# Flamingo block: batch 0 in blocks of 1536 and 512 rows around batch 1, and an opening of 12 tiles

### What does this kernel compute?

```python
h = jnp.tanh(txt_proj[:, None, :, :] + feat_proj[:, :, None, :] + b[None, None, :, :][..., 0, :])
rho = jnp.einsum('bftd,d->bft', h, w[:, 0])
rho = rho + (1.0 - qm)[:, None, :] * NEG
att = jax.nn.softmax(rho, axis=-1)
txt_h = jnp.einsum('bft,btd->bfd', att, textual_features)
w_s = jnp.tanh(jnp.einsum('bfd,od->bfo', txt_h, Wcw) + bcw)
b_s = jnp.tanh(jnp.einsum('bfd,od->bfo', txt_h, Wcb) + bcb)
return w_s * features + b_s
...
x = x + jnp.tanh(g_xattn[0]) * _L0_xattn_ref(_layernorm(x, axis=-1), ...)
x = x + jnp.tanh(g_ffn[0]) * _L0_ffn_ref(_layernorm(x, axis=-1), ...)   # gated, 8-bit fake quantisation
```

### Which lines change?

Batch 0 is done in 1536 rows first; its last 512 rows (tiles 12 to 15) come as the last stage, and batch 1 runs whole, with 2048 rows, between them. The units keep their 6144 columns. The opening handles 12 tiles: four in a first statistics group, eight in a second. The text is transposed and projected ahead of the tiles, 12 pieces are computed in three parts of 512 rows, the first straight from PSUM, and VectorE takes over the copies of tiles 8 to 11 and of the features. The tiles 12 to 15 are loaded, normalised and projected again in the second stage. The softmax of batch 0's first block has three parts and that of batch 1 four. The piece numbers of the weight jobs are set anew. The third to sixth pair of tiles is asked for only when the second has landed, and Ws ahead of W.

```diff
@@ -38,15 +38,20 @@
     STAGE = EC * T
     PIECES = 3 * STAGE
     PER_B, LAST = STAGE, 2 * STAGE
-    WIDTH = (S, S - 512, 512)
+    WIDTH = (S - 512, S, 512)
     SLOT, NSLOT = 3 * S, 3
     UNITS = []
-    for stage, sizes in enumerate(([3] * (STAGE // 3) + [STAGE % 3], [4] * (STAGE // 4), [12] * (STAGE // 12) + [4] * 2)):
+    for stage, sizes in enumerate(([4] * (STAGE // 4), [3] * (STAGE // 3) + [STAGE % 3], [12] * (STAGE // 12) + [4] * 2)):
         for n in sizes:
             UNITS.append((sum(u[1] for u in UNITS), n, WIDTH[stage]))
     assert sum(u[1] for u in UNITS) == PIECES
     UNIT_OF = [u for u, (_, n, _) in enumerate(UNITS) for _ in range(n)]
-    EARLY, FIRST = 9, 6
+    EARLY, FIRST = 12, 4
+    HEAD = BT - 4
+    PARTS = (3, 4)
+
+    def turn_of(i):
+        return i if i < HEAD else HEAD + i - BT if i >= BT else TILES - BT + i
     KG = -(-T // 32)
     Q4 = 4
     JT = 4
@@ -274,56 +282,65 @@
             before, n, old = UNITS[u - NSLOT]
             return before + min(n, -(-(p + 1 - first) * width // old))
 
-        MAX0_AT = {12 + 4 * i: i for i in range(BT)}
+        MAX0_AT = {EARLY + 4 * i: i for i in range(HEAD)}
         TEXT_AT = {8 + 8 * (e - 1): e for e in range(1, EC)}
         BIAS_AT = {later(at): e for at, e in TEXT_AT.items()}
         SPREAD_AT, CROW_AT, MASK_AT = 15, 27, 80
-        STATS_AT = {84 + 4 * i: i for i in range(BT)}
-        CHAIN_AT = {148 + 2 * k: k for k in range(2)}
-        NORM_AT = {172 + 6 * i: i for i in range(BT)}
+        CHAIN_AT = {148 + 2 * k: (2, BT, BT, k) for k in range(2)}
+        CHAIN_AT.update({470 + 2 * k: (3, HEAD, 4, k) for k in range(2)})
+        NORM_AT = {172 + 6 * i: BT + i for i in range(BT)}
+        NORM_AT.update({512 + 6 * i: HEAD + i for i in range(4)})
         MAX1_AT = {at + 2: i for at, i in NORM_AT.items()}
         COPY_AT = {later(at): i for at, i in NORM_AT.items()}
 
         FEATS, FEAT_AT = [], {}
         for ph in range(B * EC):
...
+            turns = {3: (-17, -9, 2), 5: (20, 30, 40, 50)}.get(ph, (10, 20, 30, 40))
+            for part in range(PARTS[ph // EC]):
                 if ph:
                     for k in range(EC):
                         FEAT_AT[(ph - 1) * T + turns[part] + 2 * k] = len(FEATS), k
                 FEATS.append((ph // EC, ph % EC, part, ph % 2, part * 512))
-        for k in range(2):
-            for i in range(EC):
-                FEAT_AT[(B * EC - 1) * T + 10 + 12 * k + 2 * i] = len(FEATS), i
-            FEATS.append((1, 2 + k, Q4 - 1, 0, k * 512))
-        LAST_FEAT = ((0, 3 * 512), (1, 3 * 512), (0, 0), (0, 512))
+        TAILF = len(FEATS)
+        for e in range(EC):
+            for k in range(EC):
+                FEAT_AT[548 + 12 * e + 2 * k] = len(FEATS), k
+            FEATS.append((0, e, 3, 0, e * 512))
 
         FEAT_COPY_AT = {max(later(at), T * (FEATS[f][1] - 1)): f
                         for at, (f, k) in FEAT_AT.items() if k == EC - 1}
+        assert len(FEAT_COPY_AT) == len(FEATS) - 3
+
+        def rows_needed(f):
         def feats_before(p):
             if p >= LAST:
...
         RHO_AT.update({LAST + 30 + 4 * k: (1, k) for k in range(KG)})
         TSCORE_AT = {PER_B + at: (0, c) for c, at in enumerate((18, 22, 40, 46))}
         TSCORE_AT.update({LAST + at: (1, c) for c, at in enumerate((46, 52, 100, 112))})
         SHIFT_AT = {PER_B + at: (0, c) for c, at in enumerate((32, 37, 54, 60))}
         SHIFT_AT.update({LAST + at: (1, c) for c, at in enumerate((84, 96, 140, 152))})
         EXP_AFTER = {UNIT_OF[at] + 1: f for at, f in SHIFT_AT.items()}
+        assert len(EXP_AFTER) == Q4 * B
-        ROWQ = (Q4, Q4 - 1)
-        MSTD_AT, SD_AT = 520, 530
+        ROWQ = PARTS
+        MSTD_AT, SD_AT = 545, 590
...
@@ -478,47 +496,48 @@
                 nc.scalar.activation(xnT[:, :, i * P:(i + 1) * P], bank(TB[i % 2]).rearrange("p (k c) -> p k c", k=EC),
                                      ACT.Identity).then_inc(xnT_ready, 1)
 
-            def copy_feat_first(part):
-                act.wait_ge(projected, part + 1)
-                nc.scalar.activation(feat[:, 0, part * 512:(part + 1) * 512], bank(FB[part % 2]), ACT.Identity)\
-                  .then_inc(feat_ready, 1)
-
             def early_tanh(part, t0, t1):
-
-                act.wait_ge(feat_ready, part + 1)
+                if part:
+                    act.wait_ge(feat_ready, 1 if part == 1 else 3)
+                else:
+                    act.wait_ge(projected, 1)
                 act.wait_ge(atxt_ready, 1)
                 cols = slice(part * 512, (part + 1) * 512)
                 for t in range(t0, t1):
-                    last = nc.scalar.activation(ring[:, t * S + part * 512:t * S + part * 512 + 512], feat[:, 0, cols], ACT.Tanh, bias=atxt[:, 0, t:t + 1])
-                    if part == Q4 - 1:
+                    last = nc.scalar.activation(early_rows[:, t, cols], feat[:, 0, cols] if part else bank(HEADB[0]),
+                                                ACT.Tanh, bias=atxt[:, 0, t:t + 1])
+                    if part == 2:
                         last.then_inc(early_done, 1)
-
-            for i in range(4):
-                copy_first(i)
+                if part == 0 and t1 == EARLY:
+                    last.then_inc(head_read, 1)
+
+            def summed_tanh(part, t0, t1, sums):
+                act.wait_ge(early_sums, sums)
+                block = early_rows[:, t0:t1, part * 512:(part + 1) * 512]
+                last = nc.scalar.activation(block, block, ACT.Tanh)
+                if part == 2:
+                    last.then_inc(early_done, t1 - t0)
+
             act.wait_ge(txt_transposed, 1)
             for h in range(2):
                 last = nc.scalar.activation(txtT[:, 2 * h:2 * h + 2, :],
                                             bank(h)[:, 0:2 * B * T].rearrange("p (k n) -> p k n", k=2), ACT.Identity)
             last.then_inc(txt_copied, 1)
-            copy_feat_first(0)
             act.wait_ge(txt_projected, 1)
+            act.wait_ge(cols_ready, 1)
             nc.scalar.activation(atxt[:, 0, :], bank(AB[0])[:, 0:B * T], ACT.Identity, bias=bcol[:, 0:1])\
               .then_inc(atxt_ready, 1)
+            for i in range(4):
+                copy_first(i)
+            early_tanh(0, 0, 5)
             for i in range(4, 8):
                 copy_first(i)
-            early_tanh(0, 0, FIRST)
-            copy_feat_first(1)
-            for i in range(8, 12):
-                copy_first(i)
-            early_tanh(1, 0, FIRST)
-            copy_feat_first(2)
+            early_tanh(0, 5, EARLY)
+            early_tanh(1, 0, 9)
+            summed_tanh(1, 9, EARLY, 3)
             early_tanh(2, 0, FIRST)
-            held = ring[:, FIRST * S:EARLY * S].rearrange("p (t r) -> p t r", t=EARLY - FIRST)
-            act.wait_ge(half_sums, EARLY - FIRST)
-            nc.scalar.activation(held[:, :, 0:S // 2], held[:, :, 0:S // 2], ACT.Tanh)
-            early_tanh(Q4 - 1, 0, FIRST)
-            act.wait_ge(half_sums, 2 * (EARLY - FIRST))
-            nc.scalar.activation(held[:, :, S // 2:S], held[:, :, S // 2:S], ACT.Tanh).then_inc(early_done, EARLY - FIRST)
+            summed_tanh(2, FIRST, 8, 3 + 4)
+            summed_tanh(2, 8, EARLY, 3 + 8)
 
             act.wait_ge(scal_in, 96)
             nc.scalar.activation(tg[:, :], scal[:, 0:2], ACT.Tanh)
@@ -692,30 +713,38 @@
                 v.tensor_scalar(atxt[:, e, :], bank(AB[e])[:, 0:B * T],
                                 bcol[:, e:e + 1], None, ALU.add).then_inc(atxt_ready, 1)
 
-            first_stats(0, 2, 0)
-            first_stats(2, 4, 1)
-            first_stats(4, 6, 2)
-            first_stats(6, BT // 2, 3)
-            for i in range(12, BT):
+            def copy_head(i):
                 dve.wait_ge(xnT_ready, i)
                 dve.wait_ge(xn_transposed, i + 1)
                 v.tensor_copy(xnT[:, :, i * P:(i + 1) * P], bank(TB[i % 2]).rearrange("p (k c) -> p k c", k=EC))\
                  .then_inc(xnT_ready, 1)
 
-            def half_sum(half):
-                rows = slice(half * S // 2, (half + 1) * S // 2)
-                for t in range(FIRST, EARLY):
-                    v.tensor_scalar(ring[:, t * S:(t + 1) * S][:, rows], feat[:, 0, rows], atxt[:, 0, t:t + 1], None,
-                                    ALU.add).then_inc(half_sums, 1)
-
+            def feat_head(part):
+                dve.wait_ge(projected, part + 1)
+                move(feat[:, 0, part * 512:(part + 1) * 512], bank(HEADB[part])).then_inc(feat_ready, 1)
+
+            def early_sum(part, t0, t1):
+                rows = slice(part * 512, (part + 1) * 512)
+                dve.wait_ge(feat_ready, 1 if part == 1 else 3)
+                for t in range(t0, t1):
+                    v.tensor_scalar(early_rows[:, t, rows], feat[:, 0, rows], atxt[:, 0, t:t + 1], None,
+                                    ALU.add).then_inc(early_sums, 1)
+
+            first_stats(0, 2, 0)
+            first_norm(0, 4, 0)
```

(193 more changed lines are left out.)

### What did one profiled run look like?

The page is one execution under the profiler, slowest core; times in us unless marked ns, Lnnn a source line. Parts: engine busy times, 40 slices in busy tenths (PEclk is TensorE's granted clock), DMA queues, the critical chain, the costliest instruction groups (busy, mean ns, idle before and its releaser), DMA issues.

```text
span 1361.7 us, 17105 instructions
## 1 busy us (share of the span) xinstructions
PE 1120.5 (82%) x7029; PEld 358.1 (26%) x7051; DVE 1171.2 (86%) x1684; ACT 1243.7 (91%) x452; POOL 13.7 (1%) x32
## 2 busy tenths in 40 slices
PE   7897678788777887689798798797667689999998
PEld 5321112111122221122122122121111145444443
DVE  7988899988999998788989888777899958888776
ACT  5999999999999999999999999999999966555695
POOL 4000000000000000000000000000000000000000
PEclk9999899999888999899999999999998899999999
DMA  6000011100111001000000100000000004723195
GB/s 226 1 16 10 22 54 55 54 9 8 39 39 39 17 16 37 1 0 1 1 22 22 45 1 1 0 0 0 1 1 0 1 7 142 223 77 93 55 374 199
DMA packets 45106, 65.13 MB, mean 48 GB/s; under 512 B 19003, under 2 KB 21067, under 8 KB 45029
## 3 DMA queue, kind: packets, MB, share of 16 engines
q1 hardware_dynamic: 44128, 63.72, 14.4%
q10 hardware_dynamic: 197, 0.32, 0.1%
q0 software_dynamic: 704, 0.01, 0.0%
HBM read 46.20 MB, written 14.16 MB: 44 GB/s over the span
## 4 chain that ended last, share of the span: by engine, by line
ACT 78%; PE 19%; DVE 2%; issue 1%; DMA 0%; SPq 0%; DVEq 0%
ACT big L537 77%; PE ps L1257 10%; PE ps L1274 6%; PE ps L1056 1%; PE ps L1123 1%; PE ps L1234 0%; PE ps L1069 0%; ACT big L478 0%; PE ps L1045 0%; DMA wgu<-in_x_dram 0%; DVE big L1000 0%; ACT big L492 0%; ACT big L530 0%; ACT big L521 0%; DVE big L708 0%
## 5 line engine op out<-in xcount | busy, mean ns | idle before, releaser
L537 ACT ACTIVATE big<-big 128x6144 f32<-128x6144 f32 x204 | 1056.8, 5308 | 0.0
L743 DVE TENSOR_SCALAR big<-big,atxt 128x1536 f32<-128x1536 f32 (+2 forms) x915 | 795.1, 922 | 121.1 <-PE ps L1118 116.0
L1118 PE MATMUL ps<-big,wslide 128*32 128x512 f32 x4312 | 608.1, 621 | 184.3 <-ACT big L537 181.8
L1118 PEld LDWEIGHTS ps<-big,wslide 128*32 128x32 f32 x4312 | 131.9, 112 | 602.1 <-ACT big L537 308.8
L1257 PE MATMUL ps<-aux,wgu 128*128 128x512 bf16 x666 | 146.0, 379 | 0.7
L1056 PE MATMUL ps<-big,aux 128*128 128x512 f32 x256 | 141.6, 643 | 1.5 <-ACT big L478 1.2
L1123 PE MATMUL ps<-big,wslide 128*32 128x512 f32 x616 | 91.5, 713 | 38.6 <-ACT big L537 38.6
L582 ACT ACTIVATE aux<-ps,sgux 128x512 f32<-128x512 f32 x88 | 60.4, 688 | 68.8 <-PE ps L1257 65.0
L1257 PEld LDWEIGHTS ps<-aux,wgu 128*128 128x128 bf16 x680 | 66.5, 98 | 80.0
L1000 DVE SCALAR_TENSOR_TENSOR big<-ps,sgux,aux 128x512 f32<-128x512 f32 x88 | 66.0, 750 | 17.6 <-PE ps L1257 13.2
L1274 PE MATMUL ps<-wd,wgu 128*128 128x512 bf16 x344 | 75.6, 379 | 0.4
(11 more groups left out here) (165 smaller groups left out, 404.2 us busy)
## 6 DMA issues: line engine op xcount, KB each, us to landing
aux<-in_x_dram SPq DMA_DIRECT2D x96, 256.0 KB, 2.8
out_dram<-aux SPq DMA_DIRECT2D x32, 256.0 KB, 3.3
hidden_spill<-big SPq DMA_DIRECT2D x6, 768.0 KB, 4.3
big<-hidden_spill SPq DMA_DIRECT2D x6, 768.0 KB, 6.1
wgu<-in_x_dram SPq DMA_DIRECT2D x11, 256.0 KB, 7.3
aux<-in_L_ffn_w_gate_dram SPq DMA_DIRECT2D x11, 256.0 KB, 2.6
aux<-in_L_ffn_w_up_dram SPq DMA_DIRECT2D x11, 256.0 KB, 3.0
aux<-in_L_ffn_w_down_dram SPq DMA_DIRECT2D x4, 704.0 KB, 4.0
```

What stands on the lines that cost most here:

```text
L537: nc.scalar.activation(unit, unit, ACT.Tanh).then_inc(tanh_done, 1)
L743: v.tensor_scalar(ring[:, place(p)], src, atxt[:, e, bt * T + t:bt * T + t + 1], None, ALU.add).then_inc(sums_ready, 1)
L1118: last = mm(bank(k)[32 * part:32 * part + 32, :], wslide[:, e, 31 - g:63 - g], unit[:, part * 512:(part + 1) * 512], start=(e == 0 and g = ...
```

### What were the times without the change?

| what | value |
|---|---|
| time, median of 3 runs | 1362.88 us (1362.62 to 1363.34) |
| profiled execution, span | 1361.7 us |
| ScalarE busy | 1243.7 us (91%) |
| VectorE busy | 1171.2 us (86%) |
| TensorE matmul busy | 1120.5 us (82%) |
| tanh of the units, line 537 | 204 times, 1056.8 us, 0.0 us idle before |
| chain that ended last | ScalarE 78% (line 537 alone 77%), TensorE 19%, VectorE 2% |
| start of the first unit of line 537 in the chain | 48.94 us |

### What was predicted before the run?

ScalarE's unbroken tanh run was taken as the bound; -4.7 us (start), +1.5 us (first stage) and +2.1 us (last stage) sum to -1.1 us. Forecast 1361.5 us, between 1357.5 and 1366.0 us.

### What happened to the run time?

Run time went up by 1.0%.

The changed kernel took 1377.35 us (median; 1374.91 to 1378.78) against 1362.99 us before in the same runs: a ratio of 1.0102, 95% interval 1.0090 to 1.0114. It is 14.4 us slower. Its profiled execution spans 1373.1 us, 11.4 us more than the one before.

The account below looks back on a forecast made before the run.

Parts of the forecast that it names:

- its sum of -1.1 us: Whole kernel: -4.7 us for the earlier start, +1.5 us for VectorE in the first stage, +2.1 us of tanh waits.
- no change as the likeliest: Whole kernel: chance 0.46 for the same time, against 0.37 for faster and 0.17 for slower.
- The step that failed: Run of tanh on ScalarE: only its start, and VectorE falling behind with the adds, can move its end.
- The term for the crowded first stage: First stage, about 400 us: VectorE's batch 1 work and eight weight jobs take nearly all its slack; about 1.5 us lost.
- The strongest way to the other side: First stage: VectorE overruns by 8 us, giving 1366 us; slower had chance 0.17.
- a start 4.7 us earlier: Opening: from the first projection at 18.96 us, tanh, copies and small work end near 44.2 us, against 48.94 us before.
- 2.1 us of new waits: Last, 512-row stage: four-part soft sums and smaller operations cost VectorE about 2.4 us more; some 2.1 us return as tanh waits.

### Why was the prediction wrong?

The prediction was 1361.5 us (1362.88 us and its sum of -1.1 us give 1361.8 us), at most 1366.0 us, with no change as the likeliest; measured were 1377.35 us, 14.4 us slower than before.

- Main cause. TensorE became too full in the first stage, and the tanh, which had no wait before, stands idle 12.3 us there. Scoring a piece costs TensorE about 0.92 us with three blocks of 512 rows as with four, for the matmuls of the blocks run side by side in quarters of the array: with a fourth matmul for every piece the kernel took 1377.74 us, as without it. So moving the 1536-row pieces to the front raised the scoring of one unit from 2.78 to 3.63 us. With one projection step (one of the four matmuls that project 512 rows) of 1.06 us every two pieces, two pieces cost about 2.9 us; by this estimate a unit of three pieces takes 4.4 us of the 5.2 us that its tanh lasts, a unit of four 5.8 us. Of the difference 0.85 us is scoring, and about 0.5 us comes from the helper work being numbered in pieces: two steps instead of one and a half fall to a unit. The average does not tell it: in the kernel before, the same units of four made up the second stage, with TensorE busy 85% (318.8 of 377 us, 583 to 960 us), and tanh did not wait; in the changed first stage it is 87% (350.7 of 402 us, 44 to 446 us). What is too full are the stretches with a step behind every second piece (50.00 of 50 us busy from 44 to 94 us). Spreading the same projection steps over more pieces brought 1365.50 us, 11.9 us back, with TensorE busy 89% of the same stretch; leaving out three of four steps of the first stage's projections brought 1365.86 us.
- The step that failed: the prediction held that, once tanh runs, only one thing can hold it up, "whether VectorE ever falls behind", and summed up VectorE's own work alone. VectorE did come late, but because it stood waiting 34.6 us for TensorE's projections and transposes. The prediction priced no TensorE work at all, though the page showed it busy 82% of the span. The term for the crowded first stage was 1.5 us for VectorE; it measured 12.3 us and was mainly TensorE's. With 8 us of VectorE's maxima taken out the kernel took 1378.49 us, so at least in the first part of the stage VectorE's own load was not it. The strongest way to the other side, a VectorE overrun of 8 us in the first stage, named the right stage and the wrong engine, and its 8 us were too few. By the prediction's own terms it also gives -4.7 + 8 + 2.1 = +5.4 us, about 1368 us, where 1366 us was written: the last stage was left out of that bound.
- A second, smaller cause. In the first stage VectorE picks up products of TensorE a fixed 10 pieces after their issue, and the ring now holds 12 pieces of 1536 rows where it held 9 of 2048; so VectorE reaches them before TensorE has made them. With a distance of 13 pieces the kernel took 1373.07 us, 4.3 us back, and 7.2 of 12.9 us of tanh waits stayed. The two causes meet in the same places, and a kernel without both was not run, so their shares can't be added.
- The opening: a start 4.7 us earlier was forecast, and 4.3 us came in the changed kernel's profile (first unit at 44.52 instead of 48.84 us). In the profiles of six variants of it, which compute the same opening, the first unit started between 46.14 and 50.28 us, for the one statistics group of eight tiles waits until all of them have landed; the mean of the seven is 47.5 us, a gain of 1.3 us on the one profile before. The term was right for the best case and too large as the likeliest; that the one profile agrees with it is luck, as it has the earliest start of the seven. This moves single executions by some microseconds. It fits the median's loss of 14.4 us where the profiled execution, the fastest of the four, lost 11.4; the other three were not profiled.
- The last stage: 2.1 us of new waits were forecast from longer soft-sum operations of VectorE, and 2.4 us were there (1.07 and 1.35 us, VectorE busy 130.6 of 132 us up to 1112 us). The six variants show 2.2 to 2.6 us there too. So the step held in size and place; that the longer soft sums are its cause fits (each multiply of four parts takes 953 ns, of three 750 ns), but no run took them out.

### What carries over to other kernels?

When work is cut into units of equal size for one engine, price each unit on every engine that handles it: here tanh and adds went by columns, while scoring went by pieces, and turning three wide pieces into four narrow ones raised TensorE's scoring of a unit by 30%. Average room is not enough for an engine that works in order; helper work that comes in bursts has to fit into the unit beside it, and spreading it can be worth as much as removing it. When the depth of a ring changes, every distance counted in its pieces has to be looked at again.

### What was not expected of the hardware?

A scoring matmul uses a quarter of the array's columns. Three of them in three quarters and four in four take TensorE the same time: from 94 to 155 us it was busy 46.22 us with three for each piece and 46.40 us with four, 52 matmuls more, at a granted clock of 0.97 in both. Here an unused quarter is time lost, and nothing in the count of instructions shows it.
